# Full contraction tiles in the down products, one matmul for the last gate and up columns, and a new table of steps

## What was changed

- The last 64 hidden columns of layer 0 and of the shared part are gated on partitions 64 to 127. Their gate and up weights lie side by side, so one matmul of 128 output rows gives the gate on rows 0 to 63 and the up values on rows 64 to 127 of one PSUM bank.
- Partitions 0 to 63 of the last hidden tile and of the last tile of the layer 0 down weights are filled with zeros, on VectorE (two fills) and GpSimd (one). The down products contract over 128 rows throughout.
- The second half of an expert's down product contracts over 128 rows instead of 48. In memory the rows behind the 48 already held zeros.
- The host's layout of the weights is permuted to fit.
- ORDER is another table: another sequence of the same steps, and other PSUM tiles for them.

```diff
+def hidden_rows(m):
+    return slice(0, P) if m < FM - 1 else slice(P - LAST, P)
+
+def hidden_columns(m, gu):
+    return gu * (F0 + LAST) + m * P
...
 ORDER = """
...
-    bd:a2 bt:b0 bd:a0 bt:b1 bd:a2 bd:a1 fin ln3 sd:a0 sd:a2 sd:b1 sd:a0 os os fin os fin os ln3 fin ln3 fin ln3
-    ln3
...
+    bt:b1 bd:a1 bx:b0 bu:a2 bt:a1 bd:a0 bu:b0 bt:a0 ln3 bd:a2 bt:b0 bd:a1 bd:a1 fin ln3 os os sd:b1 sd:a2 sd:b1 fin
+    sd:a0 os fin os ln3 fin ln3 fin ln3 ln3
 """
...
                 elif kind == "up":
                     for k in range(KD):
-                        for gu in range(2):
-                            w = Q12[:, k, gu * F0 + m * P:gu * F0 + m * P + rows]
+                        for gu in range(2 if m < FM - 1 else 1):
+                            at = hidden_columns(m, gu)
+                            w = Q12[:, k, at:at + P]
                             for a in range(2):
-                                ins = mm(ps[0:rows, gu, :], w, XT[:, a, k, n * TB * P:(n + 1) * TB * P],
+                                ins = mm(ps[:, gu, :], w, XT[:, a, k, n * TB * P:(n + 1) * TB * P],
...
                 elif kind == "dn":
+                    wait(padded, 1)
+                    wait(hidden_padded, 1)
...
-                            ins = mm(ps[:, 0:D], HT0[0:rows, a, m, c:c + P], Q3[0:rows, m, :],
+                            ins = mm(ps[:, 0:D], HT0[:, a, m, c:c + P], Q3[:, m, :],
...
                 elif kind == "su":
-                            for gu in range(2):
-                                at = gu * FS + m * P
-                                ins = mm(ps[0:rows, gu, :], w[:, a, k, at:at + rows],
+                            for gu in range(2 if m < FM - 1 else 1):
+                                at = hidden_columns(m, gu)
+                                ins = mm(ps[:, gu, :], w[:, a, k, at:at + P],
...
                 elif kind == "sd":
+                    wait(hidden_padded, 2)
                     ins = cut_product([(ps[:, 0:D], 0)],
-                                      [[HTS[0:rows(m), a, m, t % TB * P:(t % TB + 1) * P] for a in range(2)] for m in range(FM)],
-                                      lambda m, b, c: ws[0:rows(m), b, W_SDN + m * D:W_SDN + (m + 1) * D])
+                                      [[HTS[:, a, m, t % TB * P:(t % TB + 1) * P] for a in range(2)] for m in range(FM)],
+                                      lambda m, b, c: ws[:, b, W_SDN + m * D:W_SDN + (m + 1) * D])
...
                 elif kind == "bd":
-                    for k, rows in ((0, P), (1, FE - P)):
+                    for k in range(2):
                         for a, c in ((0, 0), (0, 1), (1, 0)):
-                            ins = mm(ps[:, 0:D], HBT[0:rows, j % DEEP, a, k, :], down[j][k][c],
+                            ins = mm(ps[:, 0:D], HBT[:, j % DEEP, a, k, :], down[j][k][c],
...
@@ VectorE @@
+                    if i == 2:
+                        dve.wait_ge(quant, 3)
+                        v.memset(HT0[0:P - LAST, :, FM - 1, :], 0.0).then_inc(hidden_padded, 1)
...
+                    if n == 1:
+                        dve.wait_ge(pe_done, PLACE[("dn", NT - 1)][3])
+                        v.memset(HTS[0:P - LAST, :, FM - 1, :], 0.0).then_inc(hidden_padded, 1)
...
@@ GpSimd @@
+            g_.memset(Q3[0:P - LAST, FM - 1, :], 0.0).then_inc(padded, 1)
+            pool.wait_ge(padded, 1)
```

More of the change, by code:

```diff
@@ L97 @@
 ORDER = """
[L98 to L127, removed]
@@ L128 @@
-    bd:a2 bt:b0 bd:a0 bt:b1 bd:a2 bd:a1 fin ln3 sd:a0 sd:a2 sd:b1 sd:a0 os os fin os fin os ln3 fin ln3 fin ln3
-    ln3
+    cen split cen split cen split bias proj:a0 split split pg:a1 wsum proj:a0 rot rot pg:a1 proj:a2 tqk:b0 kv:a0 rot
+    sc:a1 sc:a2 split split split proj:a2 tqk:a1 tqk:a0 ret:a2 wsum vr:b1 proj:a2 sc:a1 sc:a0 sc:a2 wsum kv:b1 rot
+    rx:a1 kv:b1 tqk:b0 yg yh ret:a0 sc:a1 sc:a2 rot wo0:b1 vr:a0 gsum:a2 quant quant proj:a1 ret:b1 sc:a2 vr:b0 quant
+    rx:b1 rot proj:a1 yg ret:a0 tqk:a2 tqk:b0 rx:a1 vr:b1 kv:a2 yg rot ln0 yh proj:a0 rx:a1 tqk:b1 kv:b0 yh sc:a2
@@ new lines @@
+    sc:a0 sc:a1 sc:a2 rot yg wo0:b1 yh wo0:a1 bias ret:b0 sc:a2 sc:a1 tx0:a0 tqk:b0 vr:b1 kv:a2 ln0 ln0 wo0:b1 ln0
+    ret:a1 sc:a2 sc:a0 rx:b1 yg tx0:b0 tx0:a1 yh tx0:b1 ret:a2 vr:a0 vr:a1 wo0:b0 ln0 up:a1 split rx:b0 up:a0 cut
+    split cut up:a2 up:a1 cut cut up:a0 up:a2 cut cut yg ret:b1 rx:a1 yg yh yh dn:b0 vr:b1 wo0:a2 ln1 dn:a1 dn:a2
+    tx1:b1 rx:a0 yg ln1 ln1 yh wo0:a1 dn:b0 ln0 tx1:b1 tx1:a0 wo0:a1 qk:a2 ln1 split split qk:a0 qk:a1 tx1:b1 tx0:b0
+    ln0 ln0 split tq:a2 tq:a1 qk:a0 mx:a2 mx:a0 tq:a1 mx:a2 mx:a1 mx:a0 tq:a2 tx0:b0 mx:a1 mx:a0 mx:a2 tm:b1 mx:a1
@@ new lines @@
+    mx:a2 mx:a0 mx:a2 mx:a1 mx:a0 mx:a2 tm:b1 mx:a1 tx0:b0 tx0:b1 mx:a0 mx:a1 up:a2 cut up:a0 mx:a1 up:a2 mx:a0 cut
+    up:a1 mx:a2 tm:b1 mx:a1 cut cut up:a0 tm:b0 up:a1 cut se:a0 se:a2 se:a0 cut se:a1 pv:b0 se:a2 dn:a0 ln1 pv pv
+    split se:a1 se:a0 se:a2 dn:b1 ln1 tx1:a1 pv se:a0 dn:b1 split split pv:b0 se:a2 se:a1 tx1:b1 qk:a0 pv se:a2 pv
+    se:a1 se:a0 ln1 tx1:b1 split qk:a2 pv qk:a1 dn:b1 ln1 se:a2 se:a0 pv:b0 se:a1 tx1:a0 pv split se:a2 pv split se:a0
+    se:a2 qk:a1 pv se:a2 se:a0 split split pv:b0 se:a0 split pv se:a2 tq:a1 tq:a0 pv tq:a2 pv mx:a1 tq:a0 mx:a2 ya:b0
@@ new lines @@
+    ya:a1 mx:a0 mx:a2 ty:a1 ty:b0 mx:a0 mx:a2 ya:b1 wo2:a0 ty:b0 mx:a0 mx:a1 mx:a2 wo2:a0 mx:a2 mx:a0 mx:a2 mx:a0
+    mx:a1 mx:a2 mx:a0 mx:a1 mx:a2 tm:b0 ya:b1 mx:a1 mx:a0 tm:b1 tm:b0 mx:a2 mx:a1 ty:b1 ln2 ln2 wo2:b0 tm:a0 wo2:a2
+    tx2:a1 tx2:b0 se:a0 se:a2 se:a0 ln2 ln2 rt:a1 rt:b0 se:a1 pv:b1 se:a2 pv se:a0 tx2:b0 tx2:a2 rc rc pv se:a1 se:a0
+    pv su:a2 se:a1 se:a0 pv:b0 se:a1 rk:a2 rk:a0 sx rt:b1 pv se:a2 pv se:a0 se:a1 rc sh sx su:a2 pv se:a1 rt:a0 rk:b1
+    pv:b0 se:a2 rc se:a1 sx su:a0 pv se:a2 rk:b1 sx sh pv se:a1 se:a2 rb:b1 pv se:a0 se:a1 sh su:a2 split su:a1 pv:b1
@@ new lines @@
+    se:a0 pv se:a2 bx:b0 bx:a0 bx:a1 pv sh pv bi su:a0 ya:a1 ya:b1 bu:a2 bu:b0 bx:b1 ty:a0 bu:a1 bx:b0 bx:a2 bt:b1
+    wo2:a0 sh sh bu:a1 bx:b0 bt:b1 bu:a0 ty:a2 ya:b1 ya:b0 bi wo2:a2 sd:b1 bx:a2 bd:b0 ln2 ln2 ty:a0 ty:a1 bt:b1 bu:a2
+    tx2:a0 tx2:b0 wo2:a1 wo2:b1 bt:a2 ln2 rt:b0 rc bu:a0 sd:b1 sd:b0 rt:a2 bd:a1 bt:b1 bx:a0 bu:a2 bd:a1 bt:b0 tx2:b1
+    rc bx:a2 bu:a0 bx:a1 ln2 bd:b0 bd:a2 rk:b0 bx:b1 tx2:a1 rt:a0 rc bt:a2 bd:a0 bt:a1 sd:b1 rt:a2 rc rk:b0 rk:a1 sx
+    sx bu:a0 sx su:a2 rk:b1 bx:b0 su:a1 bt:a2 bd:b1 bd:b0 rb:b1 bu:a0 bx:a2 sh su:a1 bi bu:b1 bt:a2 bx:b0 sx bu:a0 sh
@@ new lines @@
+    su:a1 bd:b1 bt:a0 bu:b0 sh sh bt:b1 bx:a2 bi su:a1 bd:a0 bd:b0 bt:a2 bx:a0 bd:b1 bi sh bu:b0 bt:b1 su:a1 bu:a2
+    bd:b0 bt:a0 bd:b1 bx:b0 bx:a2 bu:a1 bt:b1 bx:a0 bd:b0 bu:a2 bx:a1 bu:b0 bx:b1 sh bt:a2 bu:a0 bx:b0 bt:a1 bd:b1
+    bu:a2 bx:a0 os os bt:a1 bu:b1 bd:b0 bd:a2 bt:a1 bt:a0 bx:b0 bu:b1 bd:a2 fin fin bt:b0 bd:a1 bx:b1 bd:a0 bu:a2
+    bx:a1 bu:a0 bt:b1 bu:b0 bx:a1 bx:a0 bt:a2 bu:b1 os os bd:b0 ln3 ln3 bt:a0 bd:a1 bd:b0 fin bt:a1 bi bd:b1 bu:a0
+    bt:b1 bd:a1 bx:b0 bu:a2 bt:a1 bd:a0 bu:b0 bt:a0 ln3 bd:a2 bt:b0 bd:a1 bd:a1 fin ln3 os os sd:b1 sd:a2 sd:b1 fin
@@ L472, in build_two_layers @@
             for what in ("ln_var", "ln_rstd", "ln_done", "z_ready", "x_head", "x_rest"))
+        padded, hidden_padded = sem("weight_rows_padded"), sem("hidden_rows_padded")
         sums, quant = sem("weight_sums_ready"), sem("quantized")
@@ L533, in _ @@
             sp.dma_start(raw3[:, 0:FM - 1, :], w3[0:(FM - 1) * P, :].rearrange("(k p) n -> p k n", p=P)).then_inc(raw_in, 16)
-            sp.dma_start(raw3[0:LAST, FM - 1, :], w3[(FM - 1) * P:F0, :]).then_inc(raw_in, 16)
+            sp.dma_start(raw3[P - LAST:P, FM - 1, :], w3[(FM - 1) * P:F0, :]).then_inc(raw_in, 16)
             sp.dma_start(X[:, TB:NT, 0:D], x[TB * P:NT * P, :].rearrange("(t p) d -> p t d", p=P)).then_inc(x_in[1], 16)
@@ L638, in _, with of_expert @@
             offset, down = {}, {}
-            def of_expert(rows, half, j, first, n):
-                return ws[0:rows, half, first:first + (NE - 1) * REC + n][:, bass.ds(offset[j], n)]
+            def of_expert(half, j, first, n):
+                return ws[:, half, first:first + (NE - 1) * REC + n][:, bass.ds(offset[j], n)]
             for step in SCHEDULE:
@@ L757, in _ @@
                     _, n, m = step
-                    rows = P if m < FM - 1 else LAST
                     if m == 0:
@@ L883, in _ @@
                     wait(sh_rest, NTH[("sh", t // TB, FM - 1)])
-                    def rows(m):
-                        return P if m < FM - 1 else LAST
+                    wait(hidden_padded, 2)
                     ins = cut_product([(ps[:, 0:D], 0)],
-                                      [[HTS[0:rows(m), a, m, t % TB * P:(t % TB + 1) * P] for a in range(2)] for m in range(FM)],
-                                      lambda m, b, c: ws[0:rows(m), b, W_SDN + m * D:W_SDN + (m + 1) * D])
+                                      [[HTS[:, a, m, t % TB * P:(t % TB + 1) * P] for a in range(2)] for m in range(FM)],
```

(63 more changed lines are left out.)

## What the kernel has to compute

```python
# layer 0, F = 704; q() rounds a weight to -1, 0, 1
hidden = sigmoid(x @ q(w1).T) * (x @ q(w2).T)
y = hidden @ q(w3).T
# layer 1: a shared part, F = 704, and 8 experts of F = 176, top 2
sh = (silu(x @ Wg) * (x @ Wu)) @ Ws_down * sigmoid(x @ W_sgate.T)
h = silu(x @ We_gate[e]) * (x @ We_up[e])
y = sh + sum over the two picked e of combine[e] * (h @ We_down[e])
```

## Where the time went without the edit

| what | value |
|---|---|
| median of 3 runs | 429.35 us (426.02 to 431.05) |
| the profiled execution, its time and its span | 428.79 us, 427.1 us |
| busy, share of the span: PE, PEld, DVE, ACT, POOL | 83%, 48%, 70%, 52%, 42% |
| chain that ended last: PE, DVE, ACT, issue, POOL | 53%, 23%, 14%, 4%, 3% |
| PE lines in the chain: L625, L877, L931, L768, L917 (psum_a) | 8%, 6%, 5%, 5%, 4% |

### Profiler output for the unedited kernel

One profiled execution on the slowest core, in us unless ns is written; L12 is line 12 of the kernel. 1 busy time (PEld: TensorE's weight loads), 2 busy tenths in 40 slices (PEclk: granted clock), 3 DMA queues, 4 the chain that ended last, 5 costly groups with the idle time before them and its releaser, 6 DMA issues.

```text
span 427.1 us, 7480 instructions
## 1 busy us (share of the span) xinstructions
PE 354.1 (83%) x2700; PEld 203.5 (48%) x2700; DVE 299.3 (70%) x775; ACT 221.8 (52%) x464; POOL 178.1 (42%) x218
## 2 busy tenths in 40 slices
PE   0887796799889779889798788887999999999990
PEld 0343664575466433344265243233566645566560
DVE  4566578554677997365379987766888887777625
ACT  4495843454517324789863147674434434555510
POOL 3257476634632004542321013683224464446743
PEclk9997998658999989999989669899999999999996
DMA  7999999102101000044110000114201125242242
GB/s 237 333 246 220 220 234 271 59 2 48 44 1 51 2 0 2 0 125 149 49 51 2 0 2 1 52 51 124 65 14 43 58 75 151 75 148 100 88 143 67
DMA packets 25976, 38.48 MB, mean 90 GB/s; under 512 B 2258, under 2 KB 21266, under 8 KB 25938
## 3 DMA queue, kind: packets, MB, share of 16 engines
q1 hardware_dynamic: 23732, 31.93, 28.2%
q0 software_dynamic: 2208, 6.07, 4.0%
HBM read 30.88 MB, written 17.49 MB: 113 GB/s over the span
## 4 chain that ended last, share of the span: by engine, by line
PE 53%; DVE 23%; ACT 14%; issue 4%; POOL 3%; DMA 1%; SPq 1%; POOLq 0%; DVEq 0%; ACTq 0%
PE psum_a L625 8%; DVE arena_mixers L1353 7%; PE psum_a L877 6%; PE psum_a L931 5%; PE psum_a L768 5%; PE psum_a L917 4%; ACT arena_mixers L1082 4%; PE psum_b L625 3%; PE psum_b L839 2%; ACT cut_weights L953 2%; PE psum_a L690 2%; PE psum_a L800 2%; PE psum_a L829 1%; PE psum_b L779 1%; PE psum_b L924 1%
## 5 line engine op out<-in xcount | busy, mean ns | idle before, releaser
L1562 POOL TENSOR_TENSOR ln_rstd<-ln_mean_var,minus_half 128x1 f32<-128x1 f32 x32 | 22.3, 697 | 68.5 <-DVE ln_mean_var L1187 68.4
L625 PE MATMUL psum_a<-cut_weights,x_transposed 128*128 128x512 f16 (+1 forms) x210 | 38.8, 335 | 13.6 <-DVE cut_weights L1196 12.4
L1353 DVE TENSOR_REDUCE arena_mixers<-psum_a 128x2 f16<-128x768 f32 (+3 forms) x44 | 47.2, 1126 | 1.0 <-PE psum_a L813 0.9
L1082 ACT ACTIVATE arena_mixers<-psum_a 128x1024 f32<-128x1024 f32 (+2 forms) x48 | 40.7, 887 | 7.7 <-PE psum_a L829 7.6
L1551 POOL DMA_INDIRECT expert_out<-block_out,arena_ffn x30 | 29.4, 979 | 26.4 <-ACT block_out L1131 23.0
L1579 POOL TENSOR_SCALAR_AFFINE_SELECT arena_mixers<-arena_mixers 128x256 f32<-128x256 f32 (+1 forms) x48 | 24.2, 514 | 35.8 <-ACT arena_mixers L1082 35.7
L877 PE MATMUL psum_a<-x_transposed,cut_weights 128*128 128x512 f16 (+1 forms) x144 | 33.8, 385 | 0.7 <-ACT arena_mixers L1082 0.6
L625 PEld LDWEIGHTS psum_a<-cut_weights,x_transposed 128*128 128x128 f16 x210 | 20.0, 104 | 29.2 <-DVE cut_weights L1196 13.1
L917 PE MATMUL psum_a<-cut_weights,stage 128*128 x180 | 31.6, 314 | 0.8 <-DVE stage L1471 0.4
L1567 POOL TENSOR_TENSOR arena_ffn<-arena_ffn 128x512 f16<-128x512 f32 (+1 forms) x12 | 14.1, 1181 | 42.5 <-ACT arena_ffn L1054 42.5
L839 PE MATMUL psum_b<-arena_mixers 128*32 128x512 f32 (+3 forms) x256 | 24.1, 454 | 7.1 <-POOL arena_mixers L1579 5.2
(11 more groups left out here) (252 smaller groups left out, 837.5 us busy)
## 6 DMA issues: line engine op xcount, KB each, us to landing
expert_in<-in_row_init SPq DMA_DIRECT2D x1, 10140.0 KB, 50.4
stage<-in_wexp SPq DMA_DIRECT2D x9, 512.0 KB, 3.6
arena_ffn<-expert_in SPq DMA_DIRECT2D x30, 130.0 KB, 2.4
stage<-in_wsh SPq DMA_DIRECT2D x5, 437.0 KB, 11.2
arena_mixers<-expert_out SPq DMA_DIRECT2D x16, 128.0 KB, 2.6
arena_ffn<-in_w SPq DMA_DIRECT2D x1, 1408.0 KB, 6.8
stage<-in_xT SPq DMA_DIRECT2D x2, 512.0 KB, 4.2
stage<-in_wqkvg SPq DMA_DIRECT2D x2, 512.0 KB, 5.2
```

The costliest lines, as they stand in the source:

```text
L625: ins = mm(dst, lhs[k][a], rhs(k, b, col), start=(k == 0 and a == 0 and b == 0), stop=(bias_at is None and k == n - 1 and a == 1))
L1082: ins = nc.scalar.activation(heads, by_row_tile(ps, se_heads(j))[:, :, :, 0:w], ACT.Exp, scale=1.0 / 16)
L1353: v.tensor_reduce(ST[:, i, 0, h0:h0 + n_h, 48].rearrange("p (h s) -> p s h", s=2), by_row_tile(ps, n_h)[:, :, :, 0:(i + 1) * P], AX.X, ALU ...
```

## Timing with the edit

Change in run time: -7.2%.

The kernel after takes 400.47 us (median of 4 runs, 394.89 to 401.9), the kernel before beside it 429.82 us (426.02 to 431.05): a ratio of 0.9285, 95% interval 0.9169 to 0.9402. The forecast was 420 us, 410 to 431. The profiled execution took 394.89 us (span 393.2, mean granted clock 0.955 of full speed), the fastest of the four; that of the kernel before took 428.79 us (0.928). So the two profiles lie 34 us apart where the medians lie 29 us apart.

A forecast was written before the change was run, and what follows sets the result against it. The prediction took TensorE to set the pace from 315 to 400 us. From 429.35 us it took 4 (expert down), 2 (dense down) and 3 (gate and up), added 0.5 for fills: 420 us, range 410 to 431.

The forecast's parts named there:

- the new table, entered as nothing: Ahead of 315 us, where other engines release TensorE: waits may move either way; no term in the sum, most of the range.
- the 9 us booked for the tiles: Savings expected on the path: expert down products 4 us, dense down products 2, last gate and up group 3.
- The cost of a change of tile shape: Expert and dense down products: a weight tile of other than 128 rows costs extra; 0.2 us saved per product.
- Zeros are free: Down products: a 48-row matmul, 272 ns, is no shorter than its full neighbours, so filling with zeros costs nothing.
- What of that reaches the end: Feed-forward layers and expert blocks: TensorE sets the pace from 315 to 400 us, so time taken from it should reach the end.
- How much each tile gives: 30 expert products 6 us, about 4 on the path; 16 dense down 3, about 2; gate and up 4, perhaps 3.
- The strongest way to be slower: Mixers and router: new order puts waits on VectorE or late tiles there, losing about 15 us: 435 us; slower by over 1%, 0.15.

## Afterwards

### Why the prediction was wrong

**The main cause of the measured outcome is the new table of steps.** The kernel went from 429.82 to 400.47 us, a ratio of 0.9285, where 420 us was forecast. With the old tiles and the new table alone it took 0.954 of the time before (405.33 us beside 425.37); with all the new tiles and the old table it took 1.003 (427.0 us), nothing gained. So the tiles are worth about 2.7% (0.9285 / 0.9541 = 0.973), some 11 us, once the table is new. A luckier clock is not the cause: at the same mean granted clock, 0.942, an execution of the kernel before took 425.37 us and one of the new table alone 405.81.

**The step that failed: the new table, entered as nothing.** The forecast said that waits ahead of 315 us might move either way, entered the table at zero in the sum and let it make the width of the range, with 410 us at the low end. Alone it gave 20 us (425.37 to 405.33), more than twice the 9 us booked for the tiles. The kernel is a fixed sequence that all engines walk, so this sequence decides what every engine does while another is awaited. The table up to the first gate and up step gave 0.9865, the rest of it 0.9684. The clearest place lies between the fourth output projection and the first gate and up step: before there were 107 matmuls in 16.00 us, with the new table 81 in 7.62 us, as 26 matmuls of the other token half had moved ahead. Some 2.5 us of that difference were a low clock (0.54) in the profile before; the same 107 matmuls took 13.38 us at 0.88 in another kernel with the old sequence.

**The cost of a change of tile shape: right.** The forecast put 0.2 us on the weight tile of 48 rows in each expert down product. After the change two products in a row stand 0.65 us apart instead of 0.87, a saving of 0.22 us, and the 6.3 us of idle ahead of the 48-row weight loads in the expert part are gone. The Trainium skill, on the page "TensorEngine Tiling (Array Packing)", section "Key Properties", says that a change of the tiling mode drains TensorE; the trace fits that, with 0.21 us of idle of the weight load ahead of each 48-row tile, but it does not show whether the mode changed or the engine drained. Zeros are free, as forecast: a matmul of 128 rows takes 273 ns, one of 48 rows took 272.

**What of that reaches the end: this step failed too, as it was argued.** The forecast took TensorE, busy for 43.24 of 45 and 39.07 of 40 us at full clock, as setting the pace from 315 to 400 us, and booked about 9 us of 13 on the path. With the tiles alone under the old table TensorE was busy for 13.7 us less in the span (340.4 against 354.1) and the time did not move; at an equal clock 2 us came off (422.67 us at 0.948 beside 424.83 at 0.947). In the expert stretch, from the first expert up to the last expert down step, 6.7 us less of busy time became 6.1 us more of idle time; of the waits that the trace lists there, those for VectorE rose by 4.4 us and those for ScalarE by 1.0 us. VectorE's 37.94 of 45 us stood in the same row that showed TensorE's 43.24: each step of a block passes through both engines, and a shorter product only arrived earlier at a step whose place in VectorE's sequence was fixed. It was the sequence that held the gain back, not a lack of time on VectorE: with the same tiles and the new sequence in this stretch alone, the stretch lasted 98.91 us instead of 105.73, with VectorE busy for 85.84 us where it had been 87.38.

**How much each tile gives, under the new table.** The expert down product over 128 rows gave about 6 us (0.9541 to 0.9391) where the forecast had 6 in all and 4 on the path. Gate and up in one matmul and the dense down products leave about 1.1%, 5 us, where the forecast had 3 and 2; the intervals are as wide as that and do not show that they gave anything. The terms of the sum come to 420.85 us, written as 420. That the tiles' total agrees with what was booked is in part luck, as TensorE's pace under the old table, from which it was argued, let little of it through.

**The strongest way to be slower**, that the new order would add waits in the mixers and the router and cost 15 us, did not happen: with the new table alone the three stretches ahead of the expert part became shorter in the profiles. It was the right place to look, with the wrong sign.

Not settled: which words of the table matter most; whether it is the sequence or the other PSUM tiles, which no run took apart; and why the kernels with the new tiles under the old sequence, whole or up to the expert stretch, ran at a lower clock (medians of 0.934 and 0.931 against 0.947 and 0.946 of the kernel before beside them).

### What to carry to other kernels

Where all engines walk one fixed table, a saving on one engine can be worth next to nothing until the table is fitted to it, as here: time the saving with the old table, the new table without it, and both. A remainder weight tile of fewer rows can be cheaper filled up with zeros to the full shape (0.65 us against 0.87 for a product of six matmuls of 256 columns, three of them of 48 rows before), where the fill is done once. A row that shows an engine 96% busy does not say that the engine sets the pace; the second busiest engine of the same row, here VectorE, is a first guess at what it will wait for when it gets faster. And two profiles are best compared at a like granted clock: executions of one kernel, here the one before, differed by 4.5 us between 0.938 and 0.956.

### What the runs showed of the hardware

The gap ahead of a weight tile of 48 rows, 0.21 us of idle ahead of the load, was larger than the weight load itself (94 ns for 48 rows, 98 ns for 128). On the load, the Trainium skill's page "TensorE: Matmul & The Clock Gate", section "LDWEIGHTS (loading the stationary operand)", says that its time goes by columns and not by rows. On the rows 94 and 98 ns agree; on the columns the trace does not, as a load of 64 columns took 110 ns in the last shared gate and up products of the kernel before.

The granted clock of one and the same instruction sequence differs from one execution to the next, and the length can go with it. In the stretch up to the first gate and up step the kernel before and the one with the new table only behind it run the same instructions in the same order: the granted clock was 0.85 and 0.92 of full speed, TensorE was busy for 73.2 and 67.1 us, and the stretch took 100.36 and 96.02 us. In the last 16.00 us of it the kernel before was granted 0.54, near the lower of the two levels (1.2 of 2.4 GHz). The length need not follow: with the new tiles, two short fills and the old sequence the stretch took 99.89 us at 0.89.
